# A fused attention and expert kernel: scores of 16 heads in one step over four PSUM banks, folds of 8 products, own head products in strips, last tile in halves, new order of all queues

### What does this kernel compute?

```python
x = x + decay_attention(layernorm(x))      # 16 heads of 16, chunks of 128, decay mask, ternary weights
x = x + experts(layernorm(x))              # router, top 2 of 8, gelu(x @ We + be), gates, @ Wout + bout
x = x + product_attention(layernorm(x))    # q = (x Wq F1 + b1) * (x Wq F2 + b2), k alike; causal state, head norm
x = x + experts(layernorm(x))              # the same weights again

# decay_attention, per chunk and head
scores = einsum('bhtd,bhsd,hts->bhts', q, k, mask)
o = scale * (einsum('bhts,bhsd->bhtd', scores, v) + einsum('bhtd,ht,bhde->bhte', q, lam_t, S))
# product_attention
o = (inter + intra) * rsqrt(mean((inter + intra) ** 2, -1) + EPS) * norm_w
```

### Which lines change?

The scores of a tile become one step of sixteen products over the two banks of EX and the two of S, in turn on four row strips; so scores and the experts now share EX, and both wait for each other's readers. The fold no longer has the product for the last channel (ScalarE subtracts it from the weights beforehand) nor the wide bias product (the bias row is brought into the last row of the folded weights by DMA). The own tile's head products use the strip form of the other tiles, followed by a copy on ScalarE and a turn on TensorE. In the last tile the high and low parts are made in halves over two banks, the last expert group is split over two banks, the normalization moves from ScalarE to VectorE, and the square root's constants go into the activation. Every queue has a new order; of those, TensorE's start and end are shown.

```diff
@@ -316,13 +320,17 @@
                 sp.dma_start(we_f[:, k, :], wexp[:, k, :]).then_inc((ld_e0, ld_e1)[k], 16)
             for to, w in ((bd, bdiag), (wq_n, wq), (wk_n, wk)):
                 sp.dma_start(to[:], w).then_inc(ld_fold, 16)
-            sp.dma_start(b_rows, biases).then_inc(ld_fold, 16)
+            sp.dma_start(bias_f[:], biases).then_inc(ld_bias, 16)
             sp.dma_start(wout_f[:], wout).then_inc(ld_wout, 16)
             sp.dma_start(rw[:, R_OUTB:R_END], rows[:, R_OUTB:R_END].to_broadcast([P, R_END - R_OUTB])).then_inc(ld_rows, 16)
             for to, w in ((wv_f, wv), (wo_f, wo)):
                 sp.dma_start(to[:], w).then_inc(ld_b, 16)
             sp.wait_ge(s_fold, KH)
             sp.dma_start(v_last, vlast.to_broadcast([P, D])).then_inc(ld_vl, 16)
+            sp.wait_ge(s_bias, 2)
+            for to, src in ((wb_hi, bias_hi), (wb_lo, bias_lo)):
+                for m in range(4):
+                    sp.dma_start(to[P - 1:P, 1, D * m:D * m + D].bitcast(F32), src[m:m + 1, :].bitcast(F32)).then_inc(ld_unit, 16)
 
             sp.wait_ge(f_x, LAST + 1)
...
@@ -525,8 +531,8 @@
                 act.preload_act_table(ACT.Sqrt)
 
             def roots_b():
-                act.wait_ge(b_sum, 1)
-                act.activation(root[:], u2[:], ACT.Sqrt).then_inc(b_root, 1)
+                act.wait_ge(b_red, 1)
+                act.activation(root[:], u2[:], ACT.Sqrt, bias=c[:, C_HEPS:C_HEPS + 1], scale=1.0 / DH).then_inc(b_root, 1)
 
             def squares_b():
                 act.wait_ge(b_inter, 1)
...
@@ -590,6 +596,10 @@
             def squares_o(u):
                 since(act, a_o, u + 1)
                 act.activation(sq_o, TA[:, 0:D].rearrange("p (k t) -> p k t", k=KH), ACT.Square).then_inc(a_sq, 1)
+
+            def copy_o():
+                since(act, a_o, LAST + 1)
+                act.activation(sq_o, TA[:, D:2 * D].rearrange("p (k t) -> p k t", k=KH), ACT.Copy).then_inc(b_oT, 1)
 
             def norm_sums(u):
...
@@ -643,7 +658,12 @@
                 since(act, f_acc, STEPS * (u - 1) + 2 * g + 1)
                 if u == 0:
                     act.wait_ge(s_tern, 4)
-                act.activation(hb[:, g, :], EX[:, g % 2, :], ACT.Gelu_apprx_tanh).then_inc(f_gelu, 1)
+                if u == LAST and g == GROUPS - 1:
+                    act.activation(hb[:, g, 0:D], EX[:, 1, 0:D], ACT.Gelu_apprx_tanh).then_inc(f_gelu, 1)
+                    since(act, f_ex, GROUPS * u + g + 2)
+                    act.activation(hb[:, g, D:2 * D], S[:, 0:D], ACT.Gelu_apprx_tanh).then_inc(f_gelu, 1)
+                else:
+                    act.activation(hb[:, g, :], EX[:, g % 2, :], ACT.Gelu_apprx_tanh).then_inc(f_gelu, 1)
 
             def first(u):
 
...
@@ -677,13 +702,25 @@
 
             def folded_hi(k):
                 act.wait_ge(s_fold, k + 1)
-                act.activation(wb_hi[:, k, 0:4 * D], EX[:].rearrange("p g n -> p (g n)"), ACT.Copy).then_inc(s_bhi, 1)
+                act.activation(wb_hi[0:P - k, k, 0:4 * D], EX[0:P - k].rearrange("p g n -> p (g n)"),
+                               ACT.Copy).then_inc(s_bhi, 1)
 
             def last_channels():
-                act.wait_ge(ld_fold, 16 * 4)
+                act.wait_ge(ld_fold, 16 * 3)
                 for i, w in enumerate((wq_n, wk_n)):
                     last = act.activation(nl[:, i, :], w[:, :, D - 1], ACT.Copy, scale=-1.0)
                 last.then_inc(s_nl, 1)
+
+            def relative_channels():
+                act.wait_ge(s_nl, 1)
+                for i, w in enumerate((wq_n, wk_n)):
+                    for f in range(KH):
+                        last = act.activation(w[:, f, :], w[:, f, :], ACT.Identity, bias=nl[:, i, f:f + 1])
+                last.then_inc(s_sub, 1)
+
+            def biases_hi():
+                act.wait_ge(ld_bias, 16)
+                act.activation(bias_hi[:], bias_f[:], ACT.Copy).then_inc(s_bias, 1)
 
             def mixture_hi():
...
@@ -705,8 +742,16 @@
 
                 since(act, k_G, u if u < OWN_U else u - 1)
                 n = ORDER[u]
-                act.activation(v_own if u == OWN_U else v_b, values_of(u), ACT.Copy,
-                               scale=c[:, C_VALID + n:C_VALID + n + 1]).then_inc(b_vcopy, 1)
+                valid = c[:, C_VALID + n:C_VALID + n + 1]
+                if u == OWN_U:
+                    act.wait_ge(a_o, 1)
+                    act.wait_ge(p_kv, 1)
+                    for f in range(KH):
+                        last = act.activation(dense(0, f), values_of(u)[:, P * f:P * f + P].rearrange(
+                            "p (g e d) -> p g e d", e=2, d=DH), ACT.Copy, scale=valid)
+                else:
+                    last = act.activation(v_b, values_of(u), ACT.Copy, scale=valid)
+                last.then_inc(b_vcopy, 1)
 
...
@@ -944,25 +991,15 @@
             def fold(k):
 
                 if k == 0:
-                    pe.wait_ge(s_nl, 1)
-                    pe.wait_ge(s_sel, 2)
-                    pe.wait_ge(p_state, 2)
-                    pe.wait_ge(p_qT, 2)
-                    pe.wait_ge(p_kT, 2)
+                    pe.wait_ge(s_sub, 1)
+                    pe.wait_ge(a_p, 1)
                 else:
                     pe.wait_ge(s_bhi, k)
                     pe.wait_ge(s_blo, k)
                 for i in range(8):
                     m, f = i // KH, i % KH
-                    to = EX[:, m // 2, D * (m % 2) + P * f:D * (m % 2) + P * f + P]
-                    pe.matmul(to, (wq_n, wk_n, wq_n, wk_n)[m][:, f, P * k:P * k + P], bd[:, m, :], start=(i % 4 == 0),
-                              stop=False, skip_group_check=True)
-                    last = pe.matmul(to, nl[:, m % 2, f:f + 1].to_broadcast([P, P]), bd[:, m, :], start=False,
-                                     stop=(k == 0), skip_group_check=True)
-                if k == 1:
-                    for g in range(2):
-                        last = pe.matmul(EX[:, g, :], sel[:], b_rows[:, 512 * g:512 * g + 512], start=False, stop=True,
-                                         skip_group_check=True)
+                    last = pe.matmul(EX[:, m // 2, D * (m % 2) + P * f:D * (m % 2) + P * f + P],
+                                     (wq_n, wk_n, wq_n, wk_n)[m][:, f, P * k:P * k + P], bd[:, m, :], start=True, stop=True)
                 last.then_inc(s_fold, 1)
 
...
@@ -1005,27 +1042,33 @@
                                      dense(n, f), start=True, stop=True)
                 last.then_inc(p_kv, 1)
 
-            def scores(u, half):
+            def scores(u):
 
                 n = ORDER[u] if u < LAST else None
 
-                since(pe, a_p, 2 * u + half)
-                if u == 0 and half == 0:
+                since(pe, a_p, 2 * u)
+                if u == 0:
                     pe.wait_ge(p_state, 3)
                     pe.wait_ge(p_qT, 3)
                     pe.wait_ge(p_kT, 3)
+                elif u == 1:
+                    pe.wait_ge(s_bhi, 2)
+                    pe.wait_ge(s_blo, 2)
+                else:
+                    pe.wait_ge(f_gelu, GROUPS * (u - 1 if u < LAST else NT))
                 if n is None:
                     pe.wait_ge(b_qT, 1)
                     pe.wait_ge(b_kT, 1)
                 else:
                     since(pe, p_qT, n + 1)
                     since(pe, p_kT, n + 1)
-                for m in range(8):
-                    i, j = m // 2, m % 2
-                    r = slice(ROWS * (2 * half + j), ROWS * (2 * half + j) + ROWS)
-                    k_r, q_r = (kT_b[r, i % 2, i // 2, :], qT_b[r, i // 2, :]) if n is None else (
-                        kT[r, n, i % 2, i // 2, :], qT[r, n, i // 2, :])
-                    last = pe.matmul(S[:, 512 * j + P * i:512 * j + P * i + P], k_r, q_r, start=True, stop=True)
+                for i in range(4):
+                    for j in range(4):
+                        r = slice(ROWS * j, ROWS * j + ROWS)
+                        to = EX[:, j, P * i:P * i + P] if j < 2 else S[:, 512 * (j - 2) + P * i:512 * (j - 2) + P * i + P]
+                        k_r, q_r = (kT_b[r, i % 2, i // 2, :], qT_b[r, i // 2, :]) if n is None else (
+                            kT[r, n, i % 2, i // 2, :], qT[r, n, i // 2, :])
+                        last = pe.matmul(to, k_r, q_r, start=True, stop=True)
                 last.then_inc(a_sc, 1)
 
...
@@ -1044,26 +1087,24 @@
                 since(pe, a_p, 2 * u + 2)
                 if u == 0:
                     pe.wait_ge(p_v, 1)
+                if u == LAST:
+                    pe.wait_ge(b_vcopy, OWN_U + 1)
+                    since(pe, a_x, LAST)
+                slot, to = (ORDER[u], TA[:, 0:D]) if u < LAST else (0, TA[:, D:2 * D])
                 for f in range(KH):
                     for e in range(2):
                         for j in range(4):
-                            last = pe.matmul(TA[ROWS * j:ROWS * j + ROWS, P * f:P * f + P],
```

(274 more changed lines are left out.)

670 lines of the change are left out of this document (345 added, 325 removed).

### Where does the old version spend its time?

The page is one execution under the profiler, slowest core; times in us unless marked ns, Lnnn a source line. Parts: engine busy times, 40 slices in busy tenths (PEclk is TensorE's granted clock), DMA queues, the critical chain, the costliest instruction groups (busy, mean ns, idle before and its releaser), DMA issues.

```text
span 215.8 us, 4582 instructions; the slowest of 8 cores (210.2 to 215.8 us)
## 1 busy us (share of the span) xinstructions
PE 198.2 (92%) x1652; PEld 174.1 (81%) x1652; DVE 144.8 (67%) x377; ACT 106.3 (49%) x253; POOL 60.6 (28%) x100
## 2 busy tenths in 40 slices
PE   3697899999999999999999999999988999987882
PEld 3697889789887887889897888888866879977761
DVE  4587975858868887969784867778576675133171
ACT  0096497256785826282746334634559342130540
POOL 1025578818824205303322023031130201001100
PEclk9999999999999999999999999999999998896997
DMA  6999910000000000000000000000000000000000
GB/s 161 272 323 334 256 40 3 0 24 3 2 3 0 3 0 2 3 2 3 0 0 3 0 5 0 0 3 0 5 0 0 2 3 0 0 3 0 0 0 24
DMA packets 4103, 7.99 MB, mean 37 GB/s; under 512 B 497, under 2 KB 2033, under 8 KB 3826
## 3 DMA queue, kind: packets, MB, share of 16 engines
q1 hardware_dynamic: 4082, 7.71, 11.8%
HBM read 7.58 MB, written 0.13 MB: 36 GB/s over the span
## 4 chain that ended last, share of the span: by engine, by line
PE 79%; DVE 6%; ACT 6%; issue 3%; DMA 3%; POOL 1%; SPq 0%; ACTq 0%; DVEq 0%; POOLq 0%
PE EX L1131 20%; PE S L1028 9%; PE KB L1171 8%; PE S L919 4%; PE TA L1050 4%; PE TF L1149 3%; PE GB L988 3%; PE TA L1092 3%; DMA wqkv_f<-in_wqkv 3%; PE TF L923 2%; PE EX L958 2%; PE S L932 2%; PE EX L960 2%; PE TA L1063 2%; PE GB L1215 1%
## 5 line engine op out<-in xcount | busy, mean ns | idle before, releaser
L1597 DVE SCALAR_TENSOR_TENSOR wout_f<-hb,gates,wout_f 128x256 f32<-128x256 f32 x63 | 32.9, 523 | 7.3 <-ACT wout_f L655 3.6
L1131 PE MATMUL EX<-we_hi,x_hi 128*128 128x512 f32 x72 | 30.5, 423 | 1.0 <-ACT x_hi L618 1.0
L646 ACT ACTIVATE hb<-EX 128x512 f32<-128x512 f32 x36 | 21.4, 596 | 17.0 <-PE EX L1131 16.8
L1131 PE MATMUL EX<-we_hi,x_lo 128*128 128x512 f32 x72 | 28.5, 396 | 0.0
L1131 PE MATMUL EX<-we_lo,x_hi 128*128 128x512 f32 x72 | 28.4, 395 | 0.0
L1513 DVE TENSOR_TENSOR pr<-S,decay 128x1024 f32<-128x1024 f32 x16 | 19.5, 1218 | 3.5 <-PE S L1028 3.4
L383 POOL TENSOR_TENSOR r2m<-u,mhalf 128x1 f32<-128x1 f32 x8 | 4.8, 604 | 54.1 <-ACT u L598 54.1
L1028 PE MATMUL S<-qT,kT 32*128 32x128 f32 x256 | 18.6, 283 | 0.0
L1028 PEld LDWEIGHTS S<-qT,kT 32*128 32x128 f32 x256 | 15.5, 186 | 2.6 <-issue 1.6
L1131 PEld LDWEIGHTS EX<-we_hi,x_hi 128*128 128x128 f32 x72 | 13.6, 188 | 3.7 <-ACT x_hi L618 1.2
L1171 PE MATMUL KB<-wb_hi,h_hi 128*128 128x256 f32 x50 | 15.1, 302 | 1.3 <-DVE we_f L1628 1.0
(11 more groups left out here) (251 smaller groups left out, 520.2 us busy)
## 6 DMA issues: line engine op xcount, KB each, us to landing
we_f<-in_wexp SPq DMA_DIRECT2D x2, 1024.0 KB, 13.9
xs<-in_x SPq DMA_DIRECT2D x1, 896.0 KB, 9.5
wqkv_f<-in_wqkv SPq DMA_DIRECT2D x2, 384.0 KB, 4.8
sbd<-in_wlast SPq DMA_DIRECT2D x2, 256.0 KB, 8.7
kT<-in_wlast SPq DMA_DIRECT2D x2, 256.0 KB, 9.1
c<-in_cst SPq DMA_DIRECT2D x1, 330.5 KB, 6.5
wproj_f<-in_wproj SPq DMA_DIRECT2D x1, 256.0 KB, 6.7
bd<-in_bdiag SPq DMA_DIRECT2D x1, 256.0 KB
```

The source lines that it names most:

```text
L646: act.activation(hb[:, g, :], EX[:, g % 2, :], ACT.Gelu_apprx_tanh).then_inc(f_gelu, 1)
L1131: last = pe.matmul(EX[:, g % 2, :], h[:, P * k:P * k + P], w[:, k, group(g)], start=(k == 0 and i == 0), stop=(k == KH - 1 and i == 2))
L1597: dve.scalar_tensor_tensor(out=acc[:, e % 2, :], in0=h, scalar=gates[:, e:e + 1], in1=acc[:, (e + 1) % 2, :], op0=ALU.mult, op1=ALU.add).t ...
```

### How long did it take before?

| | before |
|---|---|
| time, median of 3 runs | 217.96 us (217.01 to 220.46) |
| profiled execution, its own time | 217.53 us |
| its span on the slowest core | 215.8 us (cores 210.2 to 215.8) |
| mean granted TensorE clock by core | 0.977 to 0.995 |
| PE busy | 198.2 us (92%) |
| weight loads busy | 174.1 us (81%) |
| DVE busy | 144.8 us (67%) |
| ACT busy | 106.3 us (49%) |
| POOL busy | 60.6 us (28%) |
| chain that ended last, PE's share | 79% |

### What was predicted before the run?

TensorE's queue was taken to bound the kernel from about 30 us to the last tile. Savings of 10 (scores), 4 (fold) and 5 us (tail) made 19 gross, less 6 for sharing EX left 13: 205 us, between 199 and 212.

### Faster or slower?

The changed kernel took 201.25 us (median of 10 runs, 200.12 to 202.59), the kernel before in the same comparison 218.77 us (216.70 to 221.83). The profiled execution took 200.01 us with a span of 198.2 us.

The account below looks back on a forecast made before the run.

Parts of the forecast that it names:

- the main mechanism: Whole kernel: TensorE's queue bounds it from about 30 us to the last tile, so work removed from that queue shortens it.
- the four sizes: Whole kernel: savings of 10 us for scores, 4 for fold, 5 for tail, against 6 us taken off for sharing EX.
- the fold: Both folds: half the instructions go (3.8 us) and the wide bias products (1.9 us), 5.7 us in all, counted as 4.
- the end: Tail: own heads 2 us, square root's table load some 0.8, fewer ones, halves and split last group 2.5; together 5 us.
- the price of sharing EX: Scores and experts lock each other out of EX: up to a microsecond lost per tile, 6 us taken off in all.
- nine steps: Scores: if four row strips overlap, each step saves about 1.1 us, nine steps 10 us.
- That discount: Fold: 5.7 us removed but 4 counted, as that part of the queue holds fillers and is partly bound by VectorE.
- the own tile's head products: Tail: the own heads' halves of 1.86 us become one step near 1.1 us and a turn, 2 us less.
- the square root's table load: Tail: the load of 1.28 us leaves the path, some 0.8 us of gain.
- fewer products of ones and the halves of the last tile: Tail: ones holding up the last turn (4.13 us) lose five of fourteen; with halves and split last group, 2.5 us.
- The strongest counter-case: Whole kernel: EX lock over 2 us a tile, four strips overlapping no better than two: about 223 us; slower's chance 0.03.

### Why was the prediction right, and where its sizes were off?

The forecast was 205 us, between 199 and 212, faster by over 2%; measured were 201.25 us and a ratio of 0.9253 to the kernel before, which is 16.2 us less where 13 were forecast. The direction, the range and the main mechanism held. Of the four sizes that it was added up from, two did not (the fold was taken too small, the end too large), and a third, the price of sharing EX, may have been set too high. That the errors of the fold and of the end nearly cancel is luck.

The main cause of the gain is that the sixteen score products of a tile run on four row strips of TensorE (32 rows each) at once, where they ran on two. TensorE's queue bounds the kernel (19.78 of 20 us busy in the middle before, 19.98 after), and a score step went from two halves of 1.09 us to one of 1.10 us. With the products issued on two strips and then on the two others, a step took 1.65 us and the kernel 207.32 us; with a product between that keeps the two halves apart, 2.34 us and 214.96 us. On cores with the same mean granted clock, these 4.9 and 11.2 us of added TensorE time made the span 4.1 and 10.4 us longer. From the old 2.18 us to 1.10 us, nine steps are 9.7 us, and the forecast had 10.

Four strips give just twice the rate of two here (32 instructions in 1.10 us, 16 in 1.09 us). The Trainium skill's page "TensorE: Matmul & The Clock Gate", section "Part 3: Packing small matmuls — row/col tiling", says that products on different row groups run concurrently, and the trace agrees: the products into EX and into S start 0.01 us apart. The Trainium skill's page "TensorEngine Tiling (Array Packing)", section "Restrictions and Gotchas", says that different row tiles write to different PSUM banks; the change does so by taking the two banks of EX beside the two of S, and no run here put two strips in one bank.

The fold (the products that bring the feature matrices into the weights): the forecast found 5.7 us of products removed and counted 4, since that part of the queue holds fillers and partly waits for VectorE. That discount was a step that failed. With 5.4 us of the removed work put back as repeats, the kernel took 207.08 us, 5.8 us more, and on cores with the same clock 5.1 us more. The waits of that stretch did grow with the change (1.9 to 5.2 us), but they were not slack that took up the saved work.

The end: the forecast had 5 us, 2 for the own tile's head products, 0.8 for the square root's table load and the rest for fewer products of ones and the halves of the last tile. With the old head products back the kernel took 202.76 us, 1.5 us more. From the product with the state to the store, the rest saved 2.4 us on cores at full clock, 0.85 us of it in the step that lost the table load. So the end gave some 3.9 us, about 1 less than forecast. One reading behind it was made at a low clock: the 4.13 us of products of ones began where the slowest core's granted clock was 0.50 (196 to 198 us), and on the fastest core the same products took 3.29 us. That the halves of the last tile are a cause of the saving was read from the two traces and not tested by a run of its own.

The price of sharing EX (the two banks of the expert products, which the scores now use too) was put at up to a microsecond a tile, and 6 us were taken off for all. No run measured it alone. The four parts (9.7, 5.8, 1.5 and 2.4 us) add up to 19.4 us, 3.2 us more than was gained. With scores, fold and own heads all taken back, the rest of the change made the kernel slower than before, 221.64 against 216.83 us; 3.4 us of it lie beyond the longer score step, which with the 2.4 us of the shorter end is 5.8 us, and a lower clock in that run may hold a part of it. So the new order and the shared EX together cost some 3 to 6 us, an estimate from these runs, and the forecast's 6 is its upper end. By the sum of parts, the 3.2 us by which the gain was larger than forecast are 1.8 from the fold and 2.8 from this price, less 1.1 at the end and 0.3 at the scores. How much of the price is the order and how much the lock on EX stays open. In the middle of the kernel only one wait that fits the lock was found, 0.73 us ahead of one score step, covered by a filler; another of 1.05 us, also covered by one, waits for VectorE. Without the fillers the kernel took 202.03 us, as long as with them.

Last, the forecast left out the clock. In the two profiled executions it looks like the reason why the gain was larger than forecast: the fastest cores went from 210.2 to 195.6 us, 14.6 us less, and the slowest, which set the time, from 215.8 to 198.2, 17.6 us less. Over eight other runs of the kernel before and eleven of the changed one this difference is small: the fastest core went from 211.0 to 195.9 us on average, 15.0 us less, and the slowest from 214.7 to 199.3, 15.4 us less. The mean granted clock rose from 0.987 to 0.994; since the changed kernel's cores at 0.991 took 1.6 us longer than those at 1.00, this is worth about 1 us, an estimate. What makes the clock of a core fall is not shown. The slowest core before ran at a granted clock of 0.83 from 180 to 190 us and 0.86 from 190 to 202 us, part of that time at 1.2 GHz in place of 2.4, after a stretch in which its TensorE had been busy 9.80 of 10 us; the fastest core, busy 9.81 of the same 10 us, kept 1.00.

The strongest counter-case, a lock on EX of over 2 us a tile together with strips that overlap no better than two, did not come: the strips overlapped fully, though with them held apart the kernel did take 214.96 us.

### What carries over to other kernels?

Where a matrix queue is full for most of the span, count what its products hold of the queue, by the distance from their start to the start of what follows, and not their busy time: microseconds put back there came into the span to more than eight tenths (4.1 of 4.9, 10.4 of 11.2 and 5.1 of 5.4 us), even in a stretch with some waits. Products with few rows gain from running on all row strips at once, and here it paid to borrow banks for it from a neighbour; that this needs other work in the queue, for the time in which each waits for the other's readers, is argued and was not tested. A new order or a shared buffer should be charged as a cost and tested with the saved work put back.

### What did the runs show of the hardware that had not been expected?

Strips run ahead of program order: with eight products for strips 0 and 1 issued before eight for strips 2 and 3, the later ones started 0.56 us into the step while earlier ones were still to start, and a step of expected 2.2 us took 1.65 us. The Trainium skill's page "TensorE: Matmul & The Clock Gate", section "Part 3: Packing small matmuls — row/col tiling", has products strictly in order in start and end; the starts in this trace, 171.03 for a product into S and 171.13 for earlier ones into EX, are otherwise. One small product over all rows between them, at 176.58, restored the full 2.34 us.

A fall of the granted clock was a matter of single cores here. In the changed kernel's profile core 4 (the slowest) ran from 41.8 to 46.0 us at a mean of 0.59 (1.2 GHz for most of it), behind a wait of 1.43 us ahead of its second score step. Core 0 (the fastest), 1 us further on in the same program, had the same wait, and in the 4 us ahead of that step TensorE was busy 2.57 us on both; it kept 1.00. What sets one off and not the other stays open. The views of core 4 and of core 0 (the stretch, the busy us of PE, PEld, DVE, ACT and POOL with the instructions, the granted clock, and the DMA's share and GB/s):

```profile
41.80:46.00 4.20, 4.14 (x45) 3.95 (x45) 3.54 (x7) 0.01 (x1) 3.91 (x4) 0.59 0.02 4
```

```profile
41.80:46.00 4.20, 4.20 (x46) 4.08 (x40) 3.83 (x7) 2.30 (x6) 3.36 (x4) 1.00 0.02 4
```
